# Mamba's skip term D x: from two TensorE matmuls a chunk to a GpSimd product and a VectorE addition

## The chip, the cores and the metric

The kernel runs on one core of one Trainium2 chip. The metric is the device time of one execution in microseconds. Engines: TensorE (PE: matmul; PEld: weight load), VectorE (DVE), ScalarE (ACT), GpSimd (POOL), and the DMA queues of SyncE (SP) and GpSimd. TensorE alone writes PSUM by matmul; VectorE and ScalarE read it; GpSimd works on SBUF only in this kernel.

## What is computed

Input `x` is 8 sequences of 1024 tokens with 128 channels, all float32. Three layers follow each other, each with a layer norm in front and a residual around it: half a mixture of experts (8 experts, two chosen a token, 128 to 512 to 128), a Mamba-2 block with a gated MLP, and the same mixture again:

```python
x = x + 0.5 * _L0_ffn_ref(_layernorm(x), ...)
x = x + _L0_attn_ref(_layernorm(x), ...)
x = x + 0.5 * _L0_ffn_ref(_layernorm(x), ...)
```

The change concerns the Mamba block's third line here, with `xh` the convolved and activated input in 4 heads of 64 channels and `D_param` one number a head:

```python
xh = x.reshape(b, l, NHEADS, HEADDIM)
y = ssd(xh * dt[..., None], A * dt, Bm, Cm, CHUNK)
y = y + D_param[None, None, :, None] * xh
y = rmsnorm(y.reshape(b, l, D_INNER) * jax.nn.silu(z), ssm_norm_w)
return jnp.einsum('ble,de->bld', y, out_proj_w)
```

## The kernel before

The 8192 tokens are 64 tiles of 128 tokens, held in SBUF as `X`. The two mixture layers route tokens to experts by indirect DMAs. The Mamba stage between them (about 390 to 1120 us) takes the tiles in order, as chunks of 128 tokens; four chunks are a step (`QT` = 4), so there are 16 steps, and two steps are one sequence. The state `S` is carried from chunk to chunk.

The stage is a software pipeline written out by hand. Each engine has its own `step(k, u, ...)` (TensorE line 1152, ScalarE 780, VectorE 1694, GpSimd 527), a fixed list of calls: work of step k itself, projections and convolution of step k+1, and output projection, norm and MLP of steps k-1 to k-3. Each engine works in that order and waits on semaphores, a name like `m_gy` with a count. Steps -1 to 6 are unrolled; steps 7 to 14 are four turns of a loop with two steps each (u = 1, then u = 0); then come 15 and the tail. `u` is the parity of the step and picks buffers; in a step with u = 0, chunk 0 starts a sequence and has no carried state.

For chunk i of step k:

- `chunk_a` (TensorE, 1060): transposes x (two blocks) and B to token-major and multiplies B with C into bank `psX`; `xt_` (ScalarE, 712) copies it to `XT[i % 2]`, whose columns 0 to 255 are the chunk of x, token-major.
- `mask`, `weigh_d`, `weigh_w`, `mix` (VectorE, 1594 to 1623; products at L1598, L1605, L1613, L1622) make the factors `XD`, `XW` and `MT` from it.
- `skip_term` (TensorE, 1073; matmuls at L1080) multiplies the channel-major chunk `XC` with the diagonal matrix `DG` of D, two matmuls of 128x128, and begins the sum in `psY[:, 0:256]`; `chunk_y` (1083, L1090 and L1094) adds the heads' products to it and writes the carried state's part into `psY[:, 256:512]`.
- `states` (TensorE, L1103), `state` (VectorE, L1635 to L1639) renew `S`.
- `output` (VectorE, 1641): scales the carried part (L1648), adds `psY` (L1649), multiplies by the gate `SZ` (L1653) into `GY` and posts `m_gy`. In a step with u = 0, chunk 0 has only the last of the three. `link` puts a wait for the instruction's own completion behind it.
- `square` (ScalarE, L735), `turn_g` (TensorE, L1111), `copy_g` (ScalarE, L741), `out_proj` (TensorE, L1121), `join` (VectorE, L1672) carry it on; `gate_b`, `up_b`, `gated` (TensorE L1138 and L1142, VectorE L1681), `down` (L1148) and `finish` (L1686) are the MLP.

At the end of a step and the start of the next VectorE does `norm_both` and `norm_one` (L1553), `state` and `output` of the last chunk, `gated(k-3, 2)`, `seed` (L1660 to L1664), `gated(k-3, 3)`, `sums` (L1591, the instruction by which steps are counted here), `rates` (L1627), then the chunks. `rates` waits for ScalarE's `exp_b` (L750), which stands behind `xt_(k, 0)`.

GpSimd's step: `decay(k, 3)` (L512), `newton` (L500 to L503, 12 small dependent instructions from `seed`), `norm_h` (L519), in steps -1 to 3 also `gather_last` (L428, eight indirect DMAs for the mixture layer before, added by VectorE's `add_last`), `softplus_a` (L475 to L479), `residual` (L525), `softplus_b` (L484 to L492) and `decay(k+1, 0)` to `(2)`.

`DG` is made once, at lines 1774 to 1777.

Of the kernel before, what the change touches and what calls it, by code (L numbers as in the profile page):

```python
# [16 lines left out]
ALU = mybir.AluOpType  # L17
# [5 lines left out]
P = 128  # L23
# [30 lines left out]
MAGIC = float(0x5F3759DF)  # L54
POOL_PER, DVE_PER = 62, 53
LN_EPS, RMS_EPS = 1e-5, 1e-6
# [65 lines left out]
def macaron(nc, x, cst, small, wmam, w1p, w2p, b2p, out):  # L122
    ctx = ExitStack()
    with ctx:
# [36 lines left out]
        def at(which, shape):  # L161
# [8 lines left out]
            if len(shape) == 3:  # L170
# [46 lines left out]
        S = at("m", [256])  # L217
        YY = at("m", [256])
        GY = [at("m", [256]) for _ in range(2)]
        GTr = [at("m", [256]) for _ in range(2)]  # L220
# [78 lines left out]
         m_nw, m_h, m_hn, m_hT, m_ht, m_ga, m_up, m_sg, m_at, m_dn, m_xh, m_fx, m_set, m_sqh, m_alog, m_diag, m_wT,  # L299
         m_wt, m_fold, m_cw, m_hist) = (  # L300
            sem("m_" + n) for n in
            ("un unT ut ip xr z sz cvd cvp xc va ee rd da col c3 e3 sl tx r xt cm ex xd xw mt y st s u gy gt gc o sq seed"
             " nw h hn hT ht ga up sg at dn xh fx set sqh alog diag wT wt fold cw hist").split())

# [95 lines left out]
        def _(pool):  # L400
# [107 lines left out]
            def decay(k, u, i):  # L508
# [4 lines left out]
                                   ).then_inc(m_sl, 1)  # L513

            def norm_h(k, u):
                hold(m_nw, k + 2)
                hold(m_h, k + 1)
                hold(m_hT, k)
                pool.tensor_tensor(HN, HH[u], bc(NY[:, QT:2 * QT], P), ALU.mult).then_inc(m_hn, 1)  # L519
# [7 lines left out]
            def step(k, u, ahead, now, roots, back2):  # L527
                v = 1 - u
                if now:
                    decay(k, u, 3)  # L530
                if roots:
                    newton(k)
                if back2:
                    norm_h(k - 2, u)
                if isinstance(k, int) and k - FIRST < SIZE[2] // GTILES:
                    gather_last(2, k - FIRST)
                if ahead:
                    softplus_a(k + 1, v)
                if back2:
                    residual(k - 2, u)  # L540
                if ahead:
                    softplus_b(k + 1, v)
                    decay(k + 1, v, 0)
                    decay(k + 1, v, 1)
                    decay(k + 1, v, 2)

            for f in range(2):
# [9 lines left out]
                if f == 0:  # L557
                    pool.wait_ge(m_set, 1)
                    for k in range(-1, LATE + 1):
                        step(k, k % 2, True, k >= 0, k >= 1, k >= 2)  # L560
# [11 lines left out]
        def _(act):  # L572
# [139 lines left out]
            def xt_(k, i):  # L712
                I = QT * k + i
                act.wait_ge(m_tx, I + 1)

                wait(act, m_st, I - 1)
                wait(act, m_xd, I - 1)
                wait(act, m_mt, I - 1)
                act.activation(XT[i % 2], psX[:, :], ACT.Copy).then_inc(m_xt, 1)  # L719
# [126 lines left out]
            for f in range(2):  # L846
                for g in range(2):
                    route(GROUPS * f + g)
                if f == 0:
# [3 lines left out]
                    act.wait_ge(m_fold, 1)  # L853
                    act.activation(CW[:, :, :].rearrange("p t c -> p (t c)"), psO[:, :], ACT.Copy).then_inc(m_cw, 1)
                first_weights(GROUPS * f)
                for g in range(GROUPS):
# [13 lines left out]
        def _(pe):  # L870
# [122 lines left out]
            def fold():  # L993
# [5 lines left out]
                          ).then_inc(m_fold, 1)  # L999

            def turn_un(k):
                pe.wait_ge(m_un, k + 1)
# [69 lines left out]

            def skip_term(k, u, i):

                if i == 0:
                    pe.wait_ge(m_xc, QT * k + QT)
                wait(pe, m_gy, QT * k + i)
                for b in range(2):

                    pe.matmul(psY[:, b * P:(b + 1) * P], XC[u][:, b, i * P:(i + 1) * P], DG[:, b, :],  # L1080
                              start=(b == 0), stop=False)

            def chunk_y(k, u, i):
# [3 lines left out]
                pe.wait_ge(m_xd, I + 1)  # L1087
                pe.wait_ge(m_mt, I + 1)
                for h in range(HEADS):
                    last = pe.matmul(psY[:, h * HD:(h + 1) * HD], MT[i % 2][:, h, :], XD[i % 2][:, h * HD:(h + 1) * HD],  # L1090
                                     start=False, stop=(h == HEADS - 1))
                wait(pe, m_s, I)
# [59 lines left out]
            def step(k, u, ahead, now, back1, back2, back3):  # L1152
# [7 lines left out]
                if now:  # L1160
                    skip_term(k, u, 0)
                    chunk_a(k, u, 0)
# [14 lines left out]
                if now:  # L1177
                    chunk_a(k, u, 2)
                    skip_term(k, u, 1)
                if ahead:  # L1180
# [16 lines left out]
                if now:  # L1197
                    states(k, 2)
                    skip_term(k, u, 2)
                    turn_g(k, 0)  # L1200
# [13 lines left out]
                if now:  # L1214
                    skip_term(k, u, 3)
                    states(k, 3)
# [47 lines left out]
        def _(dve):  # L1264
# [376 lines left out]
            def output(k, u, i):  # L1641
# [4 lines left out]
                y = psY[:, 0:256]  # L1646
                if not (u == 0 and i == 0):
                    link(dve.tensor_tensor(heads(YY), heads(psY[:, 256:512]), bc(E3[u][:, 4 * i:4 * i + 4], HD), ALU.mult))  # L1648
                    link(dve.tensor_tensor(YY, YY, y, ALU.add))  # L1649
                    y = YY  # L1650
                wait(dve, m_gt, I - 1)
# [215 lines left out]
```

## Time and profile before

| | |
|---|---|
| median of 3 runs | 1551.94 us (1550.75 to 1552.97) |
| the profiled execution | 1551.4 us, of which its span 1549.5 us |
| mean granted clock of TensorE | 0.933 |
| Mamba stage in the span | steps 0 to 15 start at 422.2 to 1040.6 us |
| TensorE, VectorE, ScalarE, GpSimd busy | 83%, 65%, 53%, 50% of the span |

The page gives busy time of each engine over the span. "L12" is line 12 of the kernel; "out<-in" names buffers, of which the Mamba stage's all lie in one called `arena`. In a timeline a row is one instruction or several merged (xN); a bracket gives the idle time before it on its engine and what ended that. A float32 matmul appears as two records. The clock is the share of TensorE's full clock that was granted.

### The profile page before, as it was taken

The numbers are of one execution on the slowest core, as the hardware profiler recorded it, in microseconds if no ns is written. First come the engines' busy times: TensorE is split into PE (matmuls) and PEld (weight loads), VectorE is DVE, ScalarE is ACT, GpSimd is POOL, SyncE is SP. The second block draws the span as 40 slices with busy tenths as digits, with TensorE's granted clock in tenths as the row PEclk, the third lists the DMA queues.
The fourth block names the chain that finished last, engine by engine and source line by source line (L and its number), as shares of the span: only waits on it lengthen the run. The fifth ranks groups of instructions, "written<-read, shape, count | busy, mean of one in ns | idle before, by whom it ended". The sixth has DMA issues, their size and how long they took to land. (4 is left out here: it accounts for less than half of the span.)

```text
span 1549.5 us, 34173 instructions
## 1 busy us (share of the span) xinstructions
PE 1292.7 (83%) x9115; PEld 1126.5 (73%) x9116; DVE 1005.1 (65%) x3131; ACT 824.5 (53%) x2094; POOL 770.2 (50%) x1169
## 2 busy tenths in 40 slices
PE   4489999999567889997999999997760999999960
PEld 4379999999355676775767777775450999999960
DVE  6734554777487688888888888886353455447552
ACT  4346666665444555664656566662440566666630
POOL 0776376174635643443444444441137751771766
PEclk9999999999778899999999999999955999999985
DMA  9533343243000000000000000000002332442452
GB/s 348 235 102 113 92 120 118 79 122 93 24 8 14 14 15 1 1 1 1 1 2 0 1 0 1 0 0 1 0 23 65 104 107 79 124 120 83 122 163 76
DMA packets 119155, 99.80 MB, mean 64 GB/s; under 512 B 13552, under 2 KB 107760, under 8 KB 118640
## 3 DMA queue, kind: packets, MB, share of 16 engines
q1 hardware_dynamic: 102640, 64.72, 13.8%
q0 software_dynamic: 16384, 33.59, 7.6%
q8 instruction: 51, 0.84, 0.2%
q14 instruction: 80, 0.66, 0.1%
HBM read 47.40 MB, written 50.86 MB: 63 GB/s over the span
## 5 line engine op out<-in xcount | busy, mean ns | idle before, releaser
L428 POOL DMA_INDIRECT arena<-ys,pos x256 | 245.0, 957 | 231.0 <-DMA ys<-arena 149.5
L416 POOL DMA_INDIRECT xs<-arena,pos x256 | 246.5, 963 | 158.2 <-issue 77.4
L923 PE MATMUL bank<-arena 128*128 128x128 f32 x2432 | 299.8, 277 | 2.3 <-ACT arena L616 2.3
L948 PE MATMUL bank<-W,arena 128*128 x2432 | 296.6, 275 | 1.0 <-DVE arena L1435 1.0
L1435 DVE TENSOR_SCALAR arena<-bank,arena 128x128 f32<-128x128 f32 x608 | 171.2, 344 | 188.5 <-PE bank L923 145.7
L923 PEld LDWEIGHTS bank<-arena 128*128 128x128 f32 x2432 | 286.6, 194 | 3.8 <-ACT arena L616 3.8
L948 PEld LDWEIGHTS bank<-W,arena 128*128 128x128 f32 x2432 | 283.5, 192 | 1.3 <-issue 1.3
L625 ACT ACTIVATE arena<-W 128x516 f32 x304 | 177.2, 641 | 64.0 <-ACT arena L631 43.7
L631 ACT ACTIVATE arena<-bank,arena 128x128 f32<-128x128 f32 x608 | 172.5, 374 | 2.5 <-PE bank L923 2.5
L616 ACT ACTIVATE arena<-bank 128x256 f32<-128x256 f32 (+1 forms) x152 | 62.0, 408 | 195.8 <-PE bank L907 163.0
L1454 DVE TENSOR_TENSOR arena<-bank,B 128x128 f32<-128x128 f32 x304 | 73.9, 284 | 68.9 <-PE bank L948 66.6
L512 POOL TENSOR_TENSOR arena<-CST,arena 128x512 f32<-128x512 f32 x64 | 74.4, 1173 | 64.4 <-PE bank L1057 59.3
L907 PE MATMUL bank<-CST,arena 128*128 128x128 f32 x304 | 59.8, 279 | 55.0 <-DMA arena<-xs 53.5
L1057 PE MATMUL bank<-CST,arena 128*128 128x128 f32 x512 | 75.6, 298 | 32.8 <-ACT arena L778 21.8
L1057 PEld LDWEIGHTS bank<-CST,arena 128*128 128x128 f32 x512 | 70.3, 212 | 42.9 <-issue 28.1
L1142 PE MATMUL bank<-arena,WMAM 128*128 128x512 f32 x128 | 70.0, 630 | 17.3 <-DVE arena L1681 17.3
L907 PEld LDWEIGHTS bank<-CST,arena 128*128 128x128 f32 x304 | 38.3, 146 | 58.4 <-issue 58.4
L1090 PEld LDWEIGHTS bank<-arena 128*128 128x128 f32 x512 | 67.0, 198 | 15.1 <-issue 9.0
L1090 PE MATMUL bank<-arena 128*128 128x64 f32 x512 | 67.3, 276 | 11.3 <-DVE arena L1622 7.5
L1138 PE MATMUL bank<-arena,WMAM 128*128 128x512 f32 x128 | 68.6, 618 | 9.5 <-ACT arena L760 7.9
L1575 DVE SCALAR_TENSOR_TENSOR arena<-arena,SMALL 128x512 f32<-128x512 f32 x96 | 73.5, 766 | 3.4
L719 ACT ACTIVATE arena<-bank 128x512 f32<-128x512 f32 x64 | 38.4, 600 | 68.8 <-PE bank L1070 68.7
(216 smaller groups left out, 2413.0 us busy)
## 6 DMA issues: line engine op xcount, KB each, us to landing
arena<-xs SPq DMA_DIRECT2D x152, 128.0 KB
ys<-arena SPq DMA_DIRECT2D x152, 128.0 KB
xs<-arena SPq DMA_DIRECT2D x1, 4096.0 KB, 27.9
xs<-arena,pos POOLq DMA_INDIRECT x256, 2.2
arena<-ys,pos POOLq DMA_INDIRECT x256, 2.5
out<-X SPq DMA_DIRECT2D x8, 512.0 KB, 5.3
xs<-arena SPq DMA_DIRECT2D x1, 3072.0 KB, 35.8
xs<-arena SPq DMA_DIRECT2D x1, 2560.0 KB, 13.3
```

What stands on the lines that cost most here:

```text
L416: pool.indirect_dma_start(out=xs[c], out_offset=bass.IndirectOffsetOnAxis(ap=pos[g][:, w, t:t + 1], axis=0), in_=XN[:, BEGIN[c] + t, :], i ...
L428: pool.indirect_dma_start(out=rows[:, w, :], out_offset=None, in_=ys[c], in_offset=bass.IndirectOffsetOnAxis(ap=pos[c % GROUPS][:, w, t:t ...
L512: pool.tensor_tensor(SLH[i % 2], rep(LOW, HEADS), bc(DA[u][:, 4 * i:4 * i + 4], P), ALU.mult).then_inc(m_sl, 1)
L625: act.activation(w1c[2 * r + a], W1[:, ds(e[a], 1), :], ACT.Copy).then_inc(w1_ready, 1)
L631: last = act.activation(Hh[par][:, h, 0:P], psHid[par][0][:, h * P:(h + 1) * P], ACT.Relu, bias=w1c[2 * r][:, HID + h:HID + h + 1])
L907: last = pe.transpose(psTr[par][:, a * P:(a + 1) * P], xt[r][:, a, :], IDENT)
L923: last = pe.matmul(psHid[par][a][:, h * P:(h + 1) * P], w1c[2 * r + a][:, h * P:(h + 1) * P], xT[par][:, a * P:(a + 1) * P], start=True, s ...
L948: last = pe.matmul(psOut[par][:, a * P:(a + 1) * P], Hh[par][:, h, a * P:(a + 1) * P], W2[:, ds(e[a], 1), h, :], start=(h == 0), stop=(h = ...
L1057: last = pe.matmul(R[:, h * P:(h + 1) * P], SLH[i % 2][:, h, :], TRI, start=True, stop=True)
L1090: last = pe.matmul(psY[:, h * HD:(h + 1) * HD], MT[i % 2][:, h, :], XD[i % 2][:, h * HD:(h + 1) * HD], start=False, stop=(h == HEADS - 1))
L1435: last = dve.tensor_scalar(Hh[par][:, h, P:2 * P], psHid[par][1][:, h * P:(h + 1) * P], w1c[2 * r + 1][:, HID + h:HID + h + 1], 0.0, ALU.a ...
L1454: last = dve.tensor_tensor(Yb[r][:, a:a + 1, :], psOut[r % 2][:, a * P:(a + 1) * P].unsqueeze(1), B2[:, ds(e[a], 1), :], ALU.add)
```

## The change

`skip_term` leaves TensorE's step; the first of `chunk_y`'s matmuls now starts the sum and has the wait for `m_gy`. The diagonal `DG` is turned, once, into D repeated in each partition, by a matmul with a matrix of ones and a copy back. GpSimd multiplies columns 0 to 255 of `XT` by it into a new buffer `XK`, four times a step, at fixed places of its order, and VectorE's `output` adds `XK`. ScalarE waits for that product before it copies over `XT`. VectorE's linked instructions in a loop turn go from 53 to 61.

```diff
+        XK = [at("m", [256]) for _ in range(2)]
...
+            def skip_term(k, i):
+
+                I = QT * k + i
+                hold(m_xt, I + 1)
+                hold(m_gy, I - 1)
+                pool.tensor_tensor(XK[i % 2], XT[i % 2][:, 0:256], DG[:, :, :].rearrange("p b c -> p (b c)"), ALU.mult
+                                   ).then_inc(m_xk, 1)
...
                 if back2:
                     norm_h(k - 2, u)
+                if now:
+                    skip_term(k, 0)
+                    skip_term(k, 1)
                 if isinstance(k, int) and k - FIRST < SIZE[2] // GTILES:
                     gather_last(2, k - FIRST)
                 if ahead:
                     softplus_a(k + 1, v)
                 if back2:
                     residual(k - 2, u)
+                if now:
+                    skip_term(k, 2)
                 if ahead:
                     softplus_b(k + 1, v)
                     decay(k + 1, v, 0)
                     decay(k + 1, v, 1)
+                if now:
+                    skip_term(k, 3)
+                if ahead:
                     decay(k + 1, v, 2)
...
+                    pool.wait_ge(m_dset, 1)
...
                 wait(act, m_st, I - 1)
+                wait(act, m_xk, I - 1)
...
+                    act.wait_ge(m_dcol, 1)
+                    act.activation(DG[:, :, :].rearrange("p b c -> p (b c)"), psS[:, 0:256], ACT.Copy).then_inc(m_dset, 1)
...
+                pe.matmul(psS[:, 0:256], ONE, DG[:, :, :].rearrange("p b c -> p (b c)"), start=True, stop=True
+                          ).then_inc(m_dcol, 1)
...
-            def skip_term(k, u, i):
-
-                if i == 0:
-                    pe.wait_ge(m_xc, QT * k + QT)
-                wait(pe, m_gy, QT * k + i)
-                for b in range(2):
-
-                    pe.matmul(psY[:, b * P:(b + 1) * P], XC[u][:, b, i * P:(i + 1) * P], DG[:, b, :],
-                              start=(b == 0), stop=False)
...
+                wait(pe, m_gy, I)
                 for h in range(HEADS):
                     last = pe.matmul(psY[:, h * HD:(h + 1) * HD], MT[i % 2][:, h, :], XD[i % 2][:, h * HD:(h + 1) * HD],
-                                     start=False, stop=(h == HEADS - 1))
+                                     start=(h == 0), stop=(h == HEADS - 1))
...
                 y = psY[:, 0:256]
                 if not (u == 0 and i == 0):
+                    dve.wait_ge(m_xk, I + 1)
                     link(dve.tensor_tensor(heads(YY), heads(psY[:, 256:512]), bc(E3[u][:, 4 * i:4 * i + 4], HD), ALU.mult))
+                    link(dve.tensor_tensor(YY, YY, XK[i % 2], ALU.add))
                     link(dve.tensor_tensor(YY, YY, y, ALU.add))
-                    y = YY
+                else:
+                    dve.wait_ge(m_xk, I + 1)
+                    link(dve.tensor_tensor(YY, XK[i % 2], y, ALU.add))
+                y = YY
```

In TensorE's `step` the four calls of `skip_term` go: (0) ahead of `chunk_a(k, 0)`, (1) behind `chunk_a(k, 2)`, (2) behind `states(k, 2)`, (3) ahead of `states(k, 3)`.

## Rows read from the trace of the kernel before

**Rows 1.** The page's part 1: busy us, share of the span, instructions.

```profile
PE 1292.7 (83%) x9115; PEld 1126.5 (73%) x9116; DVE 1005.1 (65%) x3131; ACT 824.5 (53%) x2094; POOL 770.2 (50%) x1169
```

**Rows 2.** Busy time by stretch of the Mamba stage.

```profile
core 0: us, PE busy (x) PEld busy (x) DVE busy (x) ACT busy (x) POOL busy (x), PEclk, DMA share, GB/s
...
558.00:1002.00 444.00, 414.99 (x2435) 315.95 (x2434) 374.75 (x887) 262.12 (x615) 198.66 (x447) 0.99 0.01 2
```

**Rows 3.** The skip matmuls, line 1080: count, duration in ns min/median/max.

```profile
L1080 PE MATMUL bank<-DG,arena x256: 272/275/421, 422.4 to 1064.6; 128*128 128x128 f32 x128
```

**Rows 4.** Timeline of TensorE: start us, us, what, idle before and releaser.

```profile
841.69 1.02 PE L1142 MATMUL bank<-arena,WMAM 128*128 128x512 f32 x2
...
843.38 0.61 PE L1080 MATMUL bank<-DG,arena 128*128 128x128 f32 x4
843.83 0.49 PE L1069 MATMUL bank<-CST,arena 128*128 128x128 f32 x3
...
881.81 1.13 PE L1142 MATMUL bank<-arena,WMAM 128*128 128x512 f32 x2 [1.42 <-DVE arena L1681]
```

**Rows 5.** Timeline of VectorE, steps 9 to 11.

```profile
828.55 0.69 DVE L1681 TENSOR_TENSOR arena<-bank,arena 128x512 f32<-128x512 f32 x1 [0.66 <-ACT arena L760]
...
829.61 0.42 DVE L1649 TENSOR_TENSOR arena<-arena,bank 128x256 f32<-128x256 f32 x1
830.07 0.42 DVE L1653 TENSOR_TENSOR arena<-arena 128x256 f32<-128x256 f32 x1
...
840.19 0.68 DVE L1681 TENSOR_TENSOR arena<-bank,arena 128x512 f32<-128x512 f32 x1
...
843.43 0.18 DVE L1591 COPY arena<-bank 128x32 f32<-128x32 f32 x1
...
845.50 0.20 DVE L1627 TENSOR_TENSOR arena<-arena 128x16 f32<-128x16 f32 x1 [1.68 <-ACT arena L750]
...
848.27 0.69 DVE L1686 TENSOR_TENSOR X<-bank,arena 128x512 f32 x1 [0.98 <-PE bank L1148]
...
850.02 0.42 DVE L1653 TENSOR_TENSOR arena<-bank,arena 128x256 f32<-128x256 f32 x1
...
856.03 0.42 DVE L1648 TENSOR_TENSOR arena<-bank,arena 128x256 f32<-128x256 f32 x1 [0.75 <-PE bank L1094]
...
857.86 1.13 DVE L1672 SCALAR_TENSOR_TENSOR arena<-bank,arena 128x128 f32<-128x128 f32 x4 [0.29 <-issue]
...
883.65 0.18 DVE L1591 COPY arena<-bank 128x32 f32<-128x32 f32 x1
```

**Rows 6.** Groups of instructions, 600 to 1000 us: busy us, mean ns | idle before.

```profile
L512 POOL TENSOR_TENSOR arena<-CST,arena 128x512 f32<-128x512 f32 x40 | 47.4, 1195 | 22.3 <-PE bank L1057 18.7 <-POOL arena L492 3.2
L1575 DVE SCALAR_TENSOR_TENSOR arena<-arena,SMALL 128x512 f32<-128x512 f32 x60 | 45.1, 752 | 2.1
...
L1577 DVE SCALAR_TENSOR_TENSOR arena<-arena,SMALL 128x512 f32<-128x512 f32 x30 | 27.2, 906 | 1.1
...
L1613 DVE TENSOR_TENSOR arena<-arena 128x256 f32<-128x256 f32 x40 | 23.8, 595 | 0.0
...
L1653 DVE TENSOR_TENSOR arena<-arena 128x256 f32<-128x256 f32 x35 | 18.3, 523 | 1.2
...
L1605 DVE TENSOR_TENSOR arena<-arena 128x256 f32<-128x256 f32 x40 | 16.6, 414 | 0.0
```

**Rows 7.** Timelines of VectorE in step 2 and of GpSimd in steps 2 and 10.

```profile
515.00 0.42 DVE L1653 TENSOR_TENSOR arena<-bank,arena 128x256 f32<-128x256 f32 x1 [1.20 <-PE bank L1090]
...
528.99 1.01 DVE L1586 TENSOR_SCALAR arena<-arena 128x16 f32<-128x16 f32 x1 [3.10 <-ACT arena L745]
...
516.81 1.14 POOL L428 DMA_INDIRECT arena<-ys,pos  x1 [0.16 <-issue]
...
847.20 0.20 POOL L503 TENSOR_TENSOR arena<-arena 128x8 f32<-128x8 f32 x1 [0.18 <-POOL arena L502]
847.77 1.04 POOL L519 TENSOR_TENSOR arena<-arena 128x512 f32<-128x512 f32 x1 [0.37 <-POOL arena L503]
```

More of the change, by code:

```diff
@@ L54 @@
 MAGIC = float(0x5F3759DF)
-POOL_PER, DVE_PER = 62, 53
+POOL_PER, DVE_PER = 62, 61
 LN_EPS, RMS_EPS = 1e-5, 1e-6
@@ L299, in macaron @@
          m_nw, m_h, m_hn, m_hT, m_ht, m_ga, m_up, m_sg, m_at, m_dn, m_xh, m_fx, m_set, m_sqh, m_alog, m_diag, m_wT,
-         m_wt, m_fold, m_cw, m_hist) = (
+         m_wt, m_fold, m_cw, m_hist, m_dcol, m_dset, m_xk) = (
             sem("m_" + n) for n in
             ("un unT ut ip xr z sz cvd cvp xc va ee rd da col c3 e3 sl tx r xt cm ex xd xw mt y st s u gy gt gc o sq seed"
-             " nw h hn hT ht ga up sg at dn xh fx set sqh alog diag wT wt fold cw hist").split())
+             " nw h hn hT ht ga up sg at dn xh fx set sqh alog diag wT wt fold cw hist dcol dset xk").split())
         block = ctx.enter_context(nc.Block())
@@ L1160, in step @@
                 if now:
-                    skip_term(k, u, 0)
                     chunk_a(k, u, 0)
@@ L1178, in step @@
                     chunk_a(k, u, 2)
-                    skip_term(k, u, 1)
                 if ahead:
@@ L1198, in step @@
                     states(k, 2)
-                    skip_term(k, u, 2)
                     turn_g(k, 0)
@@ L1214, in step @@
                 if now:
-                    skip_term(k, u, 3)
                     states(k, 3)
```

## The prediction

> **What bounds the kernel now.** The page's first line comes first: TensorE is busy 83% of the span, VectorE 65%, GpSimd 50% [rows 1]. Those are means over stages with different limits, so I read the Mamba stage alone, the only one that the change touches beyond its setup. In the 444 us from 558 to 1002 us, eleven steps of 40.4 us each, TensorE is busy 93% at a granted clock of 0.99 and VectorE 84% [rows 2]. By that view TensorE is the bound, and a skip product removed is time saved. The two timelines of the same stretch say otherwise. TensorE has few gaps, but the one at 881.81 us is 1.42 us of waiting for VectorE's `gated` product (L1681) [rows 4]. VectorE in turn waits for things that come back round a loop: 1.68 us for ScalarE's exponentials (L750) and 0.98 us for TensorE's down projection (L1148) [rows 5]. So what repeats is a loop through both engines: VectorE's `gated(k-3, 2)` at a step's end; then on TensorE `up_b(3)`, `sums`, `turn_un`, `skip_term(0)`, `chunk_a(0)`; then ScalarE's `xt_(0)` and `exp_b`; then VectorE's `rates` and all that it does until the next `gated(2)`. Of a step's 40.4 us about 36 are VectorE's part of that loop (from 845.50, `rates`, to the end of the `gated` before 881.81). What VectorE gets is paid nearly in full; what TensorE loses is gained only where TensorE is on that path, or where VectorE waits for it.
>
> **The change, part by part.** The steps come in two kinds, since two are unrolled in a loop, so I count for a pair of them. I call them even (843.43 to 883.65 us) and odd.
>
> *TensorE loses* two matmuls of 128x128 a chunk. The pair takes 0.45 us from its start to the next instruction's (843.38 to 843.83) [rows 4], though each of its 256 records shows 275 ns, since they overlap [rows 3]. A step has four: 1.8 us, 28.8 us over 16 steps if nothing else counted. Only `skip_term(0)` stands on the loop: minus 0.9 for the pair of steps. The waits that move from `skip_term` to `chunk_y` (for `gy`) are for events long past and cost nothing.
>
> *VectorE gains* one addition of 128x256 for each of 64 chunks. The row for an addition of that shape with a wait for its own result behind it is L1649: 829.61 to the next at 830.07, 0.45 us [rows 5]. In the first chunk of an even step the else branch adds one as well. All eight of a pair are on the loop: plus 3.6.
>
> *VectorE then finds less to wait for.* As it comes later and TensorE earlier, the wait ahead of `output(1)` goes (0.75, even steps), so does that ahead of `join` (0.29, in both kinds), and 0.45 of the 0.66 ahead of `gated(0)`, whose chain held `skip_term(2)` [rows 5]: minus 1.8. At the odd step's end TensorE was the late one: VectorE's `gated` ended at 840.87, and TensorE came to `up_b` at 841.69 [rows 4, 5]. That 0.8 is absorbed too. The waits of 1.68 and 0.98 stay, as both ends of each move together.
>
> *GpSimd gains* four products of 128x256 from SBUF a step. The trace has this engine's products at two widths, 0.20 us for 8 columns and 1.04 for 512 [rows 7]; between them a line gives 0.62 for 256, and the ends are 0.52 (half of the wide one) and 1.04. Its own time is covered: it has work for under half of a step. What counts is where the products stand. `skip_term(0)` comes behind `norm_h`, which ends at 848.81; with 0.16 us of issue and 0.62 it is done at 849.6. VectorE starts `output(0)` at 850.02 [rows 5, 7], or 0.45 earlier without the skip matmuls, 849.6. It just fits; the odd step has 0.2 less. I take 0.3 a pair. `skip_term(2)` and (3) are done some us ahead of their use, the latter in a gap in which GpSimd waits for TensorE's decay products. What queues behind them (the softplus chain, `decay`) has over 1.5 us in hand.
>
> *Three new waits* come with the products. VectorE waits for the product ahead of `output`: behind it stand `weigh_d`, `state` and the convolution, and for these wait TensorE's `chunk_y` and `turn_g` and ScalarE's `square`; that is the 0.3 above. ScalarE waits for the product of two chunks ago before it copies over `XT`; `xt_(2)` comes six us after product (0), so it costs nothing, and if that cover went, TensorE's `chunk_a` behind it would be late by the product's 0.62. GpSimd waits for `XT` itself, ahead of everything else in its queue; this matters in step 0 alone (below).
>
> *The two engines get in each other's way.* `weigh_w` (L1613) takes 595 ns on average, and L1605, the same shape and kind, 414; L1577 takes 906 where L1575 takes 752; L1653 takes 523 [rows 6]. Per step that is 4 x 0.18 + 3 x 0.15 + 4 x 0.11, 1.6 us, which GpSimd's six wide products a step (`decay` L512 four times, 1.2 us each, and two like it) cost VectorE, or 0.27 each. A new one is half as long: 0.15, and 1.2 for the eight of a pair. The ends are nothing, if each falls beside an instruction that it does not disturb, and 0.62 each, 5.0 a pair. I stay near the low end, as the rows there are these very engines in this very stage.
> The Trainium skill, page "SBUF — State Buffer", section "Who interferes with whom", has it that a VectorE instruction with two SBUF inputs and a GpSimd instruction that reads SBUF exclude each other, and whichever starts second waits until the first is done. The rows agree: L1613, with two SBUF inputs, is the one stretched. By that rule alone the added addition, which also reads twice from SBUF, is itself exposed, and the upper end would hold if VectorE always started second.
>
> *The sum for a pair*: 3.6 + 1.2 + 0.3 - 0.9 - 1.8 - 0.8 = plus 1.6, so 0.8 a step, and for steps 3 to 15 plus 10.4.
>
> *The first three steps* also have gathers on GpSimd, eight a step. The products (0) and (1) now stand ahead of them. In step 2 `norm_h` ends at 516.65, 0.16 ahead of the gather; the product is ready at 517.4, and `output(0)` was done from 515.00 on: a new wait of 2.4 us. Later in that step VectorE waited 3.10 us for the chain that starts behind the gathers (528.99) [rows 7], which swallows it but is itself 1.2 later for the two products. So 1.2 there, and 1.0 in each of steps 0 and 1, where three additions are exposed and small waits absorb some: plus 3.2. In step 0 the gathers start some 6 us later, waiting for `XT`; GpSimd then had 5 us to wait, so it is nearly hidden. If it were not, it would cost 1 more.
>
> *The tail* adds the last `output`: 0.5. *The setup* (one matmul, one ScalarE copy beside the routing) costs nothing: TensorE and ScalarE wait there for VectorE's routing. If that cover is gone, it is under 1 us.
>
> *In all* plus 14: the profiled execution took 1551.4 us, and the median is 1551.9, so 1566.
>
> **The rivals.**
> First, **faster: TensorE is the bound.** It is busy 93%, and waited only briefly for VectorE in most steps. If the addition and the contention went wholly into VectorE's 16% of idle time, each dense step would give back 1.8 us, 13 of them 23 us: 1529. It decides where `gated(2)` ends before TensorE reaches `up_b(3)`. At the odd step's end it does by 0.8 us, at the even one's it is 1.4 late [rows 4]. Since VectorE's part of the pair grows by 3.6 at least, and its removable waits are 1.8, this needs waits that I took for fixed to go as well. Chance 0.12.
> Second, **absorbed.** No contention, no wait for the product: the pair is 3.6 - 0.9 - 1.8 - 0.8, or 0.1, a step nothing, and the early steps 1 to 2. 1552 to 1555. For it speaks that products (0) and (1) fall beside `finish` and the statistics, with one SBUF input each. Chance 0.13.
> Third, **the lock bites each time.** 0.62 for each product in place of 0.15 adds 1.9 a step, 25 in 13: 1591. Against it: today's wide products cost 0.27 each, a quarter of their length. Chance 0.08.
> Fourth, **the change is not quite what it says:** it puts a GpSimd result in front of VectorE's `output`, and if `newton` and `norm_h` slip by 0.5 us in each step, so does VectorE: 7 more, 1573, within the range. Chance 0.05.
>
> **How the numbers follow.** My forecast has 0.62 and gives 1566. The range reaches down to the absorbed case (1550) and up to where each product costs 0.4 (14 more, 1580); it leaves out the first rival and most of the third. About 3 us, 0.2%, is what a measurement can tell from no change. Slower by more takes the forecast, the third and the fourth: 0.75; same 0.12, nearly all of the second; faster 0.13.
>
> **What would show it.** Right: VectorE busy about 30 us more in all and TensorE some 29 less; TensorE waiting for L1681's line at every step's end, not every second; the waits ahead of `output(1)` and `join` gone; steps of 41.2 us. The contention: `weigh_w` and the new addition longer than 0.42. Wrong: steps under 40 us with TensorE as dense as now, VectorE's 1.68 or 0.98 shrunk (first rival); a wait of VectorE for GpSimd's product in every step (fourth); a wait of GpSimd or VectorE at each product (third).

## The result and the profile after

The changed kernel takes 1595.7 us (median of 4, 1594.2 to 1599.0) against 1551.4 for the kernel before beside it: ratio 1.028 (95% interval 1.027 to 1.030), slower by 44 us. On two other chips the same file measured 1.024 (1.022 to 1.026) and 1.023 (1.021 to 1.025). I had forecast slower, 1566 us; the range ended at 1580.

The page of the profiled execution after (span 1592.4 us), part 1 and two rows of part 2 (tenths of 40 slices):

```profile
PE 1292.5 (81%) x8861; PEld 1113.2 (70%) x8862; DVE 1048.1 (66%) x3195; ACT 824.5 (52%) x2095; POOL 815.7 (51%) x1233
...
PE   4389999998656798997888888997770899999960
...
PEclk9899999999768889998999999998955899999985
```

VectorE has 43 us more than in [rows 1] and GpSimd 45 more. TensorE has lost 254 instructions and not a microsecond of busy time here: some of its matmuls got longer, at a lower clock. (In the second execution below it has lost 10 us, 1282.8.) The two executions, split at VectorE's first instruction of each step (L1591 before, L1602 after), with a second execution of the changed kernel (on another chip) beside them; the time from one to the next, us (the tail is step 15 and what follows it, up to the last `finish`):

```
step        0    1    2    3    4    5    6    7    8    9   10   11   12   13   14  | tail  2nd mixture
before    45.8 41.9 48.3 41.5 38.4 38.8 47.0 40.0 40.5 39.1 40.2 39.1 40.2 39.1 38.5 | 75.4  433.6
after     48.5 42.5 51.1 49.0 39.4 41.8 47.7 44.2 44.0 42.2 41.4 40.8 41.4 40.0 39.3 | 80.9  437.7
after, 2nd 48.5 42.5 49.3 50.0 39.4 40.2 47.8 44.3 41.4 40.3 41.4 40.3 41.4 40.0 39.3 | 77.9  437.0
```

Of the 43 us between the spans, steps 0 to 2 have 6.1, step 3 has 7.5, steps 4 to 14 have 21.4, the tail 5.5 and the second mixture 4.1, while step 0 starts 1.8 earlier. Busy time by stretch after (columns as in [rows 2]; the stretches are steps 3 to 13, step 3, steps 8, 9 and 13, and the 100 us after the last `finish`):

```profile
562.60:1034.50 471.90, 413.48 (x2258) 304.05 (x2257) 402.85 (x932) 261.81 (x615) 228.18 (x490) 0.96 0.01 2
562.60:611.60 49.00, 40.98 (x208) 30.14 (x207) 39.72 (x96) 23.53 (x55) 27.06 (x50) 0.90 0.04 12
784.70:828.70 44.00, 38.16 (x205) 27.32 (x203) 35.90 (x80) 23.94 (x57) 19.39 (x43) 0.96 0.00 1
828.70:870.90 42.20, 38.01 (x210) 28.49 (x209) 35.51 (x83) 23.67 (x55) 20.40 (x45) 0.97 0.00 0
...
994.50:1034.50 40.00, 36.69 (x209) 26.97 (x208) 35.41 (x84) 23.67 (x55) 20.98 (x45) 1.00 0.00 0
1154.70:1254.70 100.00, 47.66 (x252) 44.74 (x253) 42.82 (x164) 34.72 (x83) 54.37 (x57) 0.56 0.14 46
```

The clock column is the one to read. TensorE runs at 2.4 or at 1.2 GHz, so a granted share of 0.96 means that 7 or 8% of the stretch ran at half clock. Added up step by step it is 34 of 472 us, where the kernel before has 7 us in the same eleven steps (all in steps 6 and 7). And where the column says 1.00 the step is only about 1 us longer than before. The same two steps 8 and 9 in the second execution of the same program, with no half clock in them:

```profile
782.50:824.00 41.50, 36.30 (x207) 26.61 (x206) 35.49 (x81) 23.96 (x57) 19.97 (x44) 1.00 0.01 2
824.00:864.30 40.30, 36.38 (x208) 26.83 (x207) 35.08 (x84) 23.68 (x55) 20.67 (x45) 1.00 0.00 0
```

44.0 and 42.2 us in one, 41.5 and 40.3 in the other, the same instructions: the lower clock has cost 4.4 us there. Step 3 shows how a stretch begins. GpSimd's timeline after, behind `newton`:

```profile
565.89 1.04 POOL L528 TENSOR_TENSOR arena<-arena 128x512 f32<-128x512 f32 x1 [0.37 <-POOL arena L504]
566.89 0.73 POOL L521 TENSOR_TENSOR arena<-arena,DG 128x256 f32<-128x256 f32 x1
568.25 0.72 POOL L521 TENSOR_TENSOR arena<-arena,DG 128x256 f32<-128x256 f32 x1 [0.63 <-ACT arena L738]
569.13 1.04 POOL L429 DMA_INDIRECT arena<-ys,pos  x1 [0.15 <-issue]
...
579.40 0.23 POOL L476 TENSOR_TENSOR arena<-arena,SMALL 128x16 f32<-128x16 f32 x1
```

The products are L521; the second waits 0.63 us for `XT`, and the gathers start 2.2 us behind `norm_h`'s end, not 0.16 as in [rows 7]. The softplus chain (L476) starts straight behind them, so everything is late by that. VectorE and TensorE, same step:

```profile
580.74 0.38 PE L1126 MATMUL bank<-CST,arena 128*128 128x128 f32 x2
...
581.32 1.01 DVE L1597 TENSOR_SCALAR arena<-arena 128x16 f32<-128x16 f32 x1 [1.24 <-ACT arena L764]
...
582.54 0.99 DVE L1633 TENSOR_TENSOR arena<-arena 128x512 f32<-128x512 f32 x1
...
583.63 1.94 PE L1105 MATMUL bank<-arena 128*128 128x64 f32 x8 [2.52 <-issue]
...
586.32 1.92 PE L1153 MATMUL bank<-arena,WMAM 128*128 128x512 f32 x2
```

VectorE waits for ScalarE's exponential of that chain. TensorE is idle for 2.5 us; its bracket names nobody, but these matmuls (L1105) wait for `mix` (L1633), which ended at 583.53, 0.1 us before they start. The clock fell in the gap, at 582.5 us, and the eight matmuls behind it take 1.94 us where eight take 1.00 elsewhere: half clock, until 589 us. Who waited in the whole stage, TensorE's largest after, at 420 to 1160 us:

```profile
PE bank L1081 <- ACT arena L797: 36.3, 12, 10.5
PE bank L1118 <- DVE arena L1624: 25.3, 17, 3.3
PE bank L1157 <- DVE arena L1697: 24.4, 9, 9.0
```

These are the decay matmuls waiting for the convolution's last block, `states` for `weigh_w`, and `up_b` for `gated`. Before, at 420 to 1120 us, the same three were:

```profile
PE bank L1057 <- ACT arena L778: 21.8, 4, 10.4
PE bank L1142 <- DVE arena L1681: 17.3, 7, 7.5
PE bank L1103 <- DVE arena L1613: 8.6, 11, 2.4
```

I had expected only the one for `gated` (L1681) to grow, at every step's end; it stands at 9 places in place of 7, not at 16, and the two others have grown as well. VectorE's own waits for the product come to little; the instruction's row and who waited for it:

```profile
L521 POOL TENSOR_TENSOR arena<-arena,DG x64: 722/729/1272, 422.3 to 1092.7; 128x256 f32<-128x256 f32 x64
...
DVE arena L1665: 4.2, 2
DVE arena L1660: 1.1, 3
```

### The profile page after: what moved, and what is told of

The parts are those of the page before. It is cut to its first block and busy times, and to the rows that moved or that the text cites. A ratio compares the mean times of both kernels' runs of the same rounds, so it can differ in the third digit from the quotient of the medians.

```text
span 1592.4 us, 33980 instructions
## 1 busy us (share of the span) xinstructions
PE 1292.5 (81%) x8861; PEld 1113.2 (70%) x8862; DVE 1048.1 (66%) x3195; ACT 824.5 (52%) x2095; POOL 815.7 (51%) x1233
## 5 line engine op out<-in xcount | busy, mean ns | idle before, releaser
L1157 PE MATMUL bank<-arena,WMAM 128*128 128x512 f32 x128 | 71.7, 644 | 24.5 <-DVE arena L1697 24.4
L1105 PEld LDWEIGHTS bank<-arena 128*128 128x128 f32 x512 | 68.7, 203 | 26.0 <-issue 19.1
L1105 PE MATMUL bank<-arena 128*128 128x64 f32 x512 | 70.2, 283 | 20.1 <-issue 11.8
L1153 PE MATMUL bank<-arena,WMAM 128*128 128x512 f32 x128 | 71.8, 645 | 9.5 <-ACT arena L779 7.9
L1586 DVE SCALAR_TENSOR_TENSOR arena<-arena,SMALL 128x512 f32<-128x512 f32 x96 | 77.2, 804 | 3.4
```

The lines of the kernel that those rows point to most:

```text
L1153: pe.matmul(psA[:, :], wm("gate")[:, b * P:(b + 1) * P], HT, start=True, stop=True).then_inc(m_ga, 1)
L1157: pe.matmul(psB[:, :], wm("up")[:, b * P:(b + 1) * P], HT, start=True, stop=True).then_inc(m_up, 1)
```

## The experiments

Theory A: the clock and the gaps. The loop's added work costs what I had, but TensorE's gaps, which got longer and more, bring stretches at half clock on top. Rival B: the work explains all, and the clock follows nothing. Later, theory D: the first four steps lose by GpSimd's queue. Kernels on different chips are compared by their ratios to the kernel before beside them.

**The three parts taken apart.** Call P the matmuls on TensorE, V VectorE's addition, G GpSimd's product. Before is P; the change is V and G. First everything away: the kernel before with D x left out.

```diff
-                    skip_term(k, u, 0)
...
-                                     start=False, stop=(h == HEADS - 1))
+                                     start=(h == 0), stop=(h == HEADS - 1))
```

> The kernel before with the skip term D x left out: no matmuls, no product, no addition. It prices TensorE's removal alone. Theory A: the loop gets 0.45 us a step shorter, but TensorE has more gaps, and the clock takes part of it back: 1540 to 1552 us. Rival B: minus 0.45 to 0.9 us a step, 1537 to 1545 us, and no more time at half clock than before. If TensorE had been the bound it would be 1523 to 1530 us.

1542.0 us, ratio 0.990 (0.987 to 0.993): 15 us less. The whole of TensorE's 28.8 us of matmuls is worth half of that, so this is also the most that any cheaper way to the skip term could bring. As a time it is inside both theories' ranges; by the ratio it would be 1537 us beside 1551.9, at the end of rival B's and below theory A's. Its five steps 9 to 13 take 192.9 us against 197.8 before, at full clock.

Then V alone, with a constant buffer in the product's place, so D x is left out again:

```diff
+                    link(dve.tensor_tensor(YY, YY, DG[:, :, :].rearrange("p b c -> p (b c)"), ALU.add))
```

> No skip matmuls, and VectorE's addition takes a constant buffer (DG) where the product would be; GpSimd makes no product, so D x is left out. Against the changed kernel it prices GpSimd's part. My prediction's terms: 3.6 less 3.5 for the pair of steps, about 0.1 a step, 1551 to 1560 us. Theory A: 1560 to 1580 us with more time at half clock than before. If GpSimd's part is nothing, it is 1590 to 1596 us.

1569.4 us, ratio 1.008 (1.006 to 1.011). Against the kernel with neither: 0.018 of 1551, 28 us for 64 additions of 0.45, 28.8 us of work. So VectorE's addition is paid in full, and nothing of it is absorbed beyond what the matmuls' removal gives by itself. The changed kernel is 23 to 31 us above V alone (16 to 25 above its second measurement, below): GpSimd's product costs nearly as much as the addition does. That GpSimd's part is nothing, the third case of the expectation, falls there.

G alone, on top of the kernel before:

```diff
+                pool.tensor_tensor(XK[i % 2], XT[i % 2][:, 0:256], DG[:, :, :].rearrange("p b c -> p (b c)"), ALU.mult
+                                   ).then_inc(m_xk, 1)
```

> The kernel before with GpSimd's four products a step and their waits added at the places of the change, but read by nobody; D x still comes from TensorE. It prices GpSimd's part alone. My prediction's terms: 0.6 us a step of contention and 1 to 2 us in the early steps, 1560 to 1565 us. Rival C (the lock is held against VectorE for each product in full): 2.5 us a step, 1585 to 1592 us. If the products cost nothing beside their wait: 1552 to 1555 us.

1576.6 us beside 1556.1, ratio 1.014 (1.011 to 1.017): 21 or 22 us, between my 10 and rival C's 33. Its steps 0 to 3 take 188.2 us against 177.6 before, 10.6 more, and its five steps 9 to 13 202.8 against 197.8, 1.0 a step.

P, V and G together:

> The changed kernel with the two skip matmuls a chunk still done by TensorE at their old places; what they write is overwritten by the next matmul, so they are work without a use. Theory A (TensorE's longer gaps bring stretches at half clock, and these make the loss greater than the loop's own): the matmuls fill gaps, fewer stretches at half clock, 1570 to 1590 us, below the changed kernel's 1596. Rival B (VectorE's and GpSimd's work on the loop explains the whole loss, the clock follows nothing): 0.45 us more a step on the loop, 1600 to 1605 us, with as many stretches at half clock as the changed kernel.

1591.3 us, ratio 1.023 (1.021 to 1.025). The changed kernel's three ratios are 1.028, 1.024 and 1.023: 128 matmuls more cost it nothing that can be told. That is against rival B, which has them at 7 us more. But theory A's "fewer stretches at half clock" isn't there: in steps 3 to 13 this kernel has 24 us of them, the changed one 34, 24 and 27 in three executions, and its steps 9 and 13, with half clock, took 42.4 and 42.2 us. Within the chips' spread it shows no gain either.

P and V:

> The kernel before with VectorE's addition of a constant buffer on top, matmuls kept, no product; the output has that constant added. Addition alone, against the kernel before. By my loop: 1.8 us a step less the waits that it fills: 0.9 to 1.2 us a step, ratio 1.009 to 1.013. Theory A: TensorE has its matmuls, so little more time at half clock than before, and less than in the kernel with the addition and no matmuls (26 us in steps 3 to 12). If the two engines' costs just add: 1.008 + 0.010 (what the matmuls' removal gave), 1.018.

1573.6 us, ratio 1.014 (1.011 to 1.016). The two costs don't just add (1.018), and the figure is just over my range. The useful rows are the windows of steps 9 to 13. This kernel first, then V alone in the same five steps:

```profile
813.10:1017.80 204.70, 188.54 (x1109) 143.15 (x1108) 173.59 (x406) 118.87 (x279) 86.48 (x201) 1.00 0.00 1
```

```profile
804.90:1014.10 209.20, 188.93 (x1031) 139.32 (x1031) 176.48 (x405) 118.89 (x279) 82.97 (x199) 0.97 0.00 0
```

With fewer matmuls the five steps took 4.5 us more, at a clock of 0.97 in place of 1.00. That is one execution of each, and a second one of V alone (below) took 203.7 us, less than this kernel. TensorE's gaps in step 12 of V alone, then in the same place of P and V:

```profile
961.38 1.16 PE L1057 MATMUL bank<-CST,arena 128*128 128x128 f32 x8 [1.52 <-ACT arena L778]
969.10 1.91 PE L1133 MATMUL bank<-arena,WMAM 128*128 128x512 f32 x2 [2.13 <-DVE arena L1671]
```

```profile
968.22 1.16 PE L1057 MATMUL bank<-CST,arena 128*128 128x128 f32 x8 [1.07 <-ACT arena L778]
975.69 1.12 PE L1142 MATMUL bank<-arena,WMAM 128*128 128x512 f32 x2 [1.88 <-DVE arena L1684]
```

Behind gaps of 1.5 and 2.1 us the pair of matmuls takes 1.91 us; behind gaps of 1.1 and 1.9 it takes 1.12. The first is TensorE at 1.2 GHz, the second at 2.4. But the gap's length doesn't decide it. V with a memset (below) has the same two gaps in step 8, the second of them here, and kept full clock:

```profile
809.61 1.12 PE L1156 MATMUL bank<-arena,WMAM 128*128 128x512 f32 x2 [2.13 <-DVE arena L1696]
```

**Matmuls into the gaps.** First in the changed kernel, with the kernel itself beside it:

```diff
+            def fill(bank, n):
+                for j in range(n):
+                    pe.matmul(bank[:, 0:P], LOW, TRI, start=True, stop=True)
...
+                    fill(psX, 6)
                     decay(n, 0)
```

> The changed kernel once more, so that the next kernel has it on the same chip. 1591 to 1601 us, ratio 1.028, by every theory.

> The changed kernel with 12 matmuls a step that have no use, at the three places where TensorE waits: 6 ahead of decay(n, 0), 3 ahead of states(k, 2), 3 ahead of up_b(k-3, 3). 2.7 us of TensorE's time a step. Theory A (gaps bring stretches at half clock, and these a large part of the loss): at least 5 us below the changed kernel beside it, and less time at half clock in steps 3 to 12 than its 34 us. Rival B (the clock follows nothing): the same or up to 20 us above, since the matmuls that don't fall into a gap delay the loop.

1587.1 and 1585.3 us, ratios 1.024 and 1.022 with intervals that overlap. Some 42 us more of TensorE's work (12 matmuls of 0.22 us in each of 16 steps) cost nothing, but gained no 5 us either. The changed kernel had this time fewer stretches at half clock than in its first profile, so there was less to win: inconclusive.

So the same with V alone, whose first profile had a stretch in nearly each step:

> The kernel with the addition only (no skip matmuls, no product, D x left out, a constant added) once more, for comparison on the same chip. Ratio 1.006 to 1.011; stretches at half clock of 2 to 4 us in most of steps 7 to 13, as in its first profile.

> The same kernel with 15 matmuls a step that have no use where TensorE waits: 6 ahead of decay(n, 0), 3 ahead of states(k, 2), 6 ahead of up_b(k-3, 3), 3.4 us of TensorE's time a step. Theory A (the gaps bring the half clock): steps 8 to 13 without half clock, 40 to 42 us each, and in all 0 to 10 us below the kernel without them although TensorE has 50 us more of work. Rival B (they come beside the gaps): as many stretches at half clock, and 5 to 20 us above.

1569.6 us (1.012, 1.011 to 1.014) and 1572.1 (1.014, 1.012 to 1.016). Steps 9 to 13 without and with the 15 matmuls:

```profile
805.70:1009.40 203.70, 183.22 (x1029) 134.93 (x1027) 175.55 (x405) 118.94 (x279) 84.87 (x201) 0.99 0.00 0
```

```profile
813.00:1018.90 205.90, 197.87 (x1179) 150.68 (x1177) 176.26 (x405) 118.87 (x279) 85.45 (x205) 1.00 0.00 0
```

With the gaps filled no step from 8 to 13 has half clock. TensorE's added work, 15 matmuls of 0.22 us in each of 16 steps, is 53 us; the kernel takes 2.5 us more, just outside theory A's "0 to 10 us below" and under rival B's 5 to 20. The half clock that went is small, though: in steps 9 to 13 it was 3.5 us in the execution beside it, where V's first had 14 us. So this supports theory A, the clock follows the gaps, and doesn't show it; what filling them gives back is about what the filling costs. It is no way to a faster kernel. Nor is it in the kernel before:

> The kernel before with 12 such matmuls a step (6, 3 and 3). It has no half clock in steps 8 to 14 to win back, and its TensorE is late at every second step's end, so the added 2.7 us a step go on the loop there: 5 to 25 us above the kernel before. If it comes out below, the gaps of the first steps matter more than I think.

1563.4 us, ratio 1.008 (1.006 to 1.010): 12 us slower, as expected. No version beats the kernel before, except the one that leaves the term out.

**The product or its place.** A memset in the product's place, first with P:

> The kernel before with the product's waits and places on GpSimd, but a memset of 128x256 in place of the product: it reads nothing from SBUF. Against the kernel with the unused product (ratio 1.014). If it is the product's holding of the read port against VectorE's instructions with two SBUF inputs: 1.002 to 1.006. If it is the place in GpSimd's order and the waits for XT: 1.009 to 1.014.

1562.8 us, ratio 1.008 (1.006 to 1.009), between the two cases. Its steps 9 to 13 take 198.2 us, 0.4 over before, so in the regular steps place and waits are nearly free, and the product itself costs 0.9 a step. The 12 us that this kernel loses are in the first four steps (181.1 against 177.6) and the tail (79.9 against 75.4) for the most part. What VectorE did in these five steps with the unused product, then with the memset (busy us, mean ns | idle before):

```profile
L1571 DVE TENSOR_SCALAR arena<-X,mean,rs 128x128 f32 x40 | 20.1, 572 | 2.8 <-issue 2.8
...
L1595 DVE SCALAR_TENSOR_TENSOR arena<-arena,SMALL 128x512 f32<-128x512 f32 x15 | 12.6, 840 | 0.5
L1656 DVE TENSOR_TENSOR arena<-arena 128x256 f32<-128x256 f32 x18 | 10.1, 558 | 0.0
...
L1671 DVE TENSOR_TENSOR arena<-arena 128x256 f32<-128x256 f32 x18 | 7.7, 428 | 0.6
...
L1604 DVE TENSOR_SCALAR arena<-arena 128x16 f32<-128x16 f32 x5 | 3.5, 693 | 0.0
```

```profile
L1594 DVE SCALAR_TENSOR_TENSOR arena<-arena,SMALL 128x512 f32<-128x512 f32 x15 | 14.6, 971 | 0.5
...
L1570 DVE TENSOR_SCALAR arena<-X,mean,rs 128x128 f32 x40 | 14.4, 444 | 2.7 <-issue 2.7
...
L1670 DVE TENSOR_TENSOR arena<-arena 128x256 f32<-128x256 f32 x18 | 9.2, 514 | 0.6
...
L1655 DVE TENSOR_TENSOR arena<-arena 128x256 f32<-128x256 f32 x18 | 7.5, 417 | 0.0
```

Each line is set against the one of the other kernel that is one line lower in the code. With the product the norm's instructions (L1571), eight a step, have 5.7 us more and the 128x256 product of L1656 has 2.6 more; the small L1604, whose mate with the memset takes 161 ns each, has 2.7 more; the convolution's last product (L1595) has 2.0 less and the one of L1671 1.5 less, as they come to lie beside other work of GpSimd. By the windows VectorE is busy 173.2 us in place of 165.8, and the five steps are 4.6 us longer: part of the added 7.4 fell into waits. The time is 0.9 a step, 0.23 us a product. One of the stretched instructions shows it plainly. The first two lines are the unused product, the other two V with a memset:

```profile
835.84 0.91 POOL L521 TENSOR_TENSOR arena<-arena,DG 128x256 f32<-128x256 f32 x1
836.09 0.69 DVE L1604 TENSOR_SCALAR arena<-arena 128x16 f32<-128x16 f32 x1
```

```profile
787.21 0.31 POOL L521 MEMSET arena<- 128x256 f32 x1
787.47 0.16 DVE L1596 TENSOR_SCALAR arena<-arena 128x16 f32<-128x16 f32 x1
```

Beside the product VectorE's instruction ends when the product does (836.78 and 836.75 us); beside the memset it takes 0.16 us.

And with V:

> The changed kernel with a memset in place of the product, so that D x is left out and VectorE adds zeros: no SBUF read by GpSimd at those places. If the product's reads stand in VectorE's way as they seemed to in the kernel before (1.014 with the product unused, 1.008 with a memset): 6 to 12 us below the changed kernel, and steps 12 and 13 shorter by 1.0 to 1.6 us together. If not: within 3 us.

1573.3 us, ratio 1.013 (1.011 to 1.016), 16 us below the changed kernel beside it, more than the expected 6 to 12. The second half of the expectation missed: steps 12 and 13 are longer (42.1 and 41.6 us), with half clock in both.

So the kernels form a chain, by ratio and by two steps (8 and 9) that had full clock in each of these executions. The last two lines are added beside the chain.

```
                               ratio           steps 8 and 9, us
before                         1               79.6
neither P, V nor G             0.990           77.6
V                              1.008, 1.012    81.0
V, memset for G                1.013           81.2
V and G, the changed kernel    1.028 to 1.023  81.7
P and G                        1.014           81.1
P and V                        1.014           82.3
```

The last step of the chain, memset to product, in the windows of these two steps (memset first):

```profile
770.30:851.50 81.20, 72.65 (x413) 53.43 (x412) 69.96 (x163) 47.63 (x112) 35.76 (x88) 1.00 0.00 1
```

```profile
782.50:864.30 81.80, 72.68 (x413) 53.45 (x412) 70.57 (x163) 47.64 (x112) 40.64 (x88) 1.00 0.00 1
```

In the changed kernel's regular steps the products cost VectorE 0.6 us a pair of steps, 0.08 each, not the 0.23 that they cost where nobody reads them. 0.5 of the 0.6 is one instruction, `steps_r`'s (0.70 us in place of 0.16, the case above).

**The first four steps.** In steps 0 to 3 everything as before, from step 4 on the change:

```diff
+        OLD = 4
...
-                if now:
+                if now and not old(k):
                     skip_term(k, 0)
                     skip_term(k, 1)
...
-                wait(act, m_xk, I - 1)
+                wait(act, m_xk, I - 1 - QT * OLD)
```

> The changed kernel once more, beside the next three on the same chip. Ratio 1.024 to 1.028, as in its two measurements. Steps 12 and 13 of its profile, where neither earlier profile had a stretch at half clock, 41.4 and 40.0 us again; in steps 3 to 9 it differs from them by the stretches at half clock alone.

> The changed kernel with steps 0 to 3, those in which GpSimd also gathers, done as before: matmuls, no product, no addition. Theory D (in these four steps the products stand in GpSimd's queue ahead of eight gathers and of the softplus chain, and the delay comes through to TensorE): the four steps fall from about 190 us to 178 to 181, and the kernel is 10 to 15 us below the changed one beside it, ratio 1.014 to 1.019. If those steps lose only by the loop's addition, as I had in the prediction (1 us each): 3 to 5 us.

1589.0 and 1579.1 us, ratios 1.023 (1.021 to 1.025) and 1.017 (1.015 to 1.020). The four steps take 176.8 us against 190.6 beside it, 13.8 less, as theory D had it; the whole gains 10 by the medians. The rest of the 13.8 went in steps 11 to 13, which took 42.6 to 43.1 us with half clock in each, where the kernel beside it had none and 40.0 to 41.4. (The second sentence of the first expectation held: 41.4 and 40.0 us.) The addition is not what these steps lose by: V alone takes 177.0 and 178.3 us for them, the kernel before 177.6; with the memset V takes 184.0.

> The changed kernel with the products at other places of GpSimd's order: product (0) ahead of norm_h, and in step 0 the two products between the gathers in place of ahead of them. The work is the same. Theory D: step 0 gets back 2 to 3 us and step 2 one or two, in all 3 to 6 us below the changed kernel beside it. If it is the products' time and not their place: within 2 us of it.

1582.9 us, ratio 1.021 (1.018 to 1.024), within the interval of the one beside it. Step 0 gained nothing (48.8 us) and step 3 two (47.7): the place alone is a small part of it, or none that this can tell.

## Why the prediction was wrong

Where the forecast's 14 us and the measured ones lie, against the kernel before, us:

```
                       forecast   first execution   second
steps 0 to 2           3.2        6.1               4.3
step 3                 0.8        7.5               8.5
steps 4 to 14          8.8        21.4              14.9
step 15 and tail       1.3        5.5               2.5
second mixture         0          4.1               3.4
ahead of step 0        0          -1.8              -1.7
```

**The step that failed in every execution** is the first steps, step 3 above all. I had worked out the delay of the gathers (1.2 us; measured 2.2, for `XT` of chunk 1 was waited for as well) and had let it go through in step 2 alone, for 3.2 us in steps 0 to 2; step 3 I had counted among the ordinary ones at 0.8. It also has gathers, and took 7.5 to 8.5 more: there the delay comes on top of a chain with no slack, ends in a gap of TensorE of 2.5 us (3.2 in the second execution), and the gap in half clock (10 us of step 3, where the kernel before has none). That these four steps are worth 14 us was shown by undoing them.

**The step that failed by more in one execution than in another** is that TensorE's own gaps were given no price. I read a granted clock of 0.99 in [rows 2] and took it to stay. In the changed kernel TensorE had 1.8 us less work a step and longer waits. In the first execution the clock fell to half in steps 5, 8 and 9, and for longer than in the kernel before in 6 and 7, and steps 4 to 14 lost 21.4 us where 11 times 1.05 are 11.6. In the second execution it fell in steps 6 and 7 alone, and the same steps lost 14.9. Steps 8 and 9 of the two executions say what the falls cost, 4.4 us there. That falls come with longer gaps is supported (by the filler in V alone, and by V alone with 31 and 17 us at half clock in steps 3 to 13 beside 14 in P and V, 7 before) and not shown: the kernel with P, V and G kept its matmuls and had as many, and equal gaps were followed by a fall in one place and by none in another. What decides it stays open.

**The bound** was right: what is added to VectorE is paid in full. **The loop's sum** came near, in part by luck. In steps with full clock the changed kernel takes 1.05 to 1.2 us more; I had 0.8. But the terms missed in opposite directions. For a pair of steps I had credited 3.5 us (0.9, 1.8 and 0.8) for what TensorE lost and VectorE no longer waited for. Measured it is 2.0, the same as when the matmuls are left out and nothing is added (77.6 against 79.6). Two of VectorE's waits in step 10, second execution, to set beside the 1.68 and 0.75 of [rows 5]:

```profile
865.94 0.22 DVE L1638 TENSOR_TENSOR arena<-arena 128x16 f32<-128x16 f32 x1 [1.29 <-ACT arena L769]
...
876.22 0.42 DVE L1660 TENSOR_TENSOR arena<-bank,arena 128x256 f32<-128x256 f32 x1 [0.35 <-PE bank L1109]
```

The wait for the exponentials shrank in both steps, which is the 0.9 for `skip_term(0)`; the one ahead of `output(1)` only halved; those ahead of `join` went, as I had it; the one ahead of `gated(0)` lost 0.24, not 0.45; and nothing shows the 0.8 that was to be absorbed at the odd step's end. On the other side I had 1.5 for GpSimd's part (1.2 of contention, 0.3 of waiting) and it is 0.8: 0.6 and 0.2. Had only one of the two been wrong, the loop would have been off by some 0.35 or 0.75 a step. The product lasts 0.73 us (median, alone 0.72), not 0.62. Of my signs, the waits ahead of `join` went and steps of some 41 us came; in the loop TensorE's wait for `gated` stayed at every second step's end, and the new addition takes 0.43 us, hardly more than 0.42.

The Trainium skill, page "SBUF — State Buffer", section "Who interferes with whom", has both kinds that were stretched. It says that a VectorE instruction with two SBUF inputs contends with a GpSimd instruction that reads SBUF and not with one that only writes it: the 128x256 product of L1656 agrees, 558 ns on average with the product and 417 with the memset. It says that `tensor_scalar` can enter two-port modes, which contend with GpSimd, and that the second to start fully blocks: L1604 agrees, as it ended with the product. (The memset beside its mate ended 0.05 us after that one began, so what a longer write would do isn't shown.) An average of 0.08 to 0.23 us a product therefore doesn't say that the lock bites in part: most of VectorE's instructions kept their length.

**The tail and the second mixture** had 0.5 beyond step 15's 0.8, and nothing; they took 5.5 and 4.1 more. In the tail the additions are exposed, as TensorE waits most of the time, and the clock is lower (0.87 against 0.95); how much of the 5.5 is each was not taken apart, and the second execution had 2.5. The second mixture is the same code. Its first 100 us before, to set beside the last row of the windows after:

```profile
1116.00:1216.00 100.00, 47.34 (x275) 44.50 (x276) 44.14 (x170) 36.17 (x85) 54.41 (x57) 0.59 0.15 47
```

TensorE did 23 instructions more in the same time at a clock of 0.59 against 0.56. In about half of the other kernels, too, this part took 436 to 438 us, in the rest 433.5 to 435.5, with no relation to their edits that I can see. Its cause is open.

Of **the rivals**, none was it. The first (TensorE the bound) is answered by the kernel without the term: 15 us, not 23 or more. The third (the lock bites each time) has its mechanism in single instructions, but 0.08 to 0.23 us a product, not 0.62. The fourth (VectorE waits for the product) is 5.3 us over the whole kernel, by the row of those who waited, 3.8 of it at one place, step 2. A clock that falls with TensorE's load was no rival of mine, and it should have been.

## What to carry to other kernels

Taking work off a busy engine is not worth that work's time (15 of 28.8 us here). Look at what its gaps become, and give a fall to half clock a price and a chance, as a range: here it was 3 to 10 us in eleven steps of one program. Waits that look removable are not a credit until the loop says who ends last: of 3.5 us a pair only 2.0 came. An addition on the engine that closes the loop is paid in full (28 us for 28.8 of work here), and moving work to GpSimd is paid again by VectorE when both read SBUF, by the few instructions that start beside it. Where a queue has a special phase (here the gathers), work out each of its steps; the delay compounds to the last of them.

## What I had not expected of the hardware

TensorE's clock fell behind gaps as short as 2.1 and 2.5 us, and elsewhere it did not behind one of 2.1 with 1.5 before it, nor behind 2.4 (step 11 of the changed kernel's first execution):

```profile
931.73 0.67 PE L1118 MATMUL bank<-arena 128*128 128x256 f32 x2 [2.38 <-DVE arena L1624]
```

A fall made its step about 2 us longer (42.2 against 40.3 in step 9, 44.0 against 41.4 in step 8). And it differs from one execution of the same program to another: 34, 24 and 27 us at half clock in steps 3 to 13 in three profiles of the changed kernel, two of them with none in steps 8 to 13. The same program measured 1.023 to 1.028.
